# Returned expert rows joined inside the next program, rstd in three spans, normalising on ScalarE

### Which function is being tuned?

```python
def _layernorm(x, axis=-1, eps=1e-05):
    m = jnp.mean(x, axis=axis, keepdims=True)
    v = jnp.var(x, axis=axis, keepdims=True)
    return (x - m) / jnp.sqrt(v + eps)

def _L1_gnn_ref(x, adj, kernel, bias, beta):
    scale = jnp.reciprocal(jnp.sum(adj, axis=1) + beta)
    agg = adj @ x + beta[:, None] * x
    return scale[:, None] * agg @ kernel + bias

def _L1_ffn_ref(x, Wr, W1s, b1s, W2s, b2s, W1p, b1p, W2p, b2p):
    shared = gelu(x @ W1s + b1s) @ W2s + b2s
    rw = jax.nn.softmax(x @ Wr, axis=-1)
    topw, topi = jax.lax.top_k(rw, K)
    ...
    return shared + routed

x = x + _L0_gnn_ref(_layernorm(x), ..., adj, 1)        # attention over the edges of adj
x = x + _L0_ffn_ref(_layernorm(x)[None], ...)[0]       # 8 experts, 2 for each token
x = x + _L1_gnn_ref(_layernorm(x), adj, kernel, bias, beta)
x = x + _L1_ffn_ref(_layernorm(x)[None], ...)[0]       # a shared expert, and 2 of 8
```

### What does the change do?

- The first experts' returned rows are no longer added at the end of the first program. The second program begins with all 16 loads of them, each group into its own buffer (in space that the second experts' weights take later), and `v_combine` of the 8 groups stands between the first steps of the aggregate on VectorE.
- The norm ahead of the aggregate is done in three spans of groups (0 to 1, 2 to 4, 5 to 7) in place of once over all 32 tiles; ScalarE normalises, with scale rstd and bias -mean*rstd. VectorE's order and TensorE's in the first 8 chunks are written out.
- The kernel, beta and bias of the aggregate are loaded in the first program.
- The splits of both biases go from GpSimd (four instructions) to one on ScalarE and one on VectorE, in both programs.
- In the second routing ScalarE normalises, and the steps stand farther apart in chunks: TensorE turns at 6 instead of 3, logits at 8 instead of 5, ranks at 11 instead of 8, choices on VectorE at 10 instead of 9.
- The second experts' returned rows are loaded at once and added between dense units 4 to 13; a group is stored when both its additions and its dense units are done.

```diff
+    def sp_got(self, sp):
+
         y = self.y_tok.rearrange("(k p t) f -> p k t f", k=2, p=P)
-        for k in range(2):
-            sp.dma_start(self.got[:, n % 2, k, :, :], y[:, k, g * TPG:(g + 1) * TPG, :]).then_inc(self.s_got[n % 2].sem, 16)
+        for g in range(NG):
+            for k in range(2):
+                sp.dma_start(self.got[g][:, k, :, :], y[:, k, g * TPG:(g + 1) * TPG, :]).then_inc(self.s_got[g].sem, 16)
...
-    def pool_biases(self, pool):
-
-        nc, G = self.core.nc, self.core.G
-        after(pool, self.s_b2, 32)
-        after(pool, self.s_const, 2)
-        G.link(nc.gpsimd.tensor_scalar(self.b2f[:, :, :], self.b2f[:, :, :], SC, None, ALU.mult))
-        G.link(nc.gpsimd.tensor_copy(self.b2h[:, :, :], self.b2f[:, :, :]))
-        G.link(nc.gpsimd.tensor_scalar(self.b2h[:, :, :], self.b2h[:, :, :], self.low2[:, 0:1], None, ALU.mult))
-        nc.gpsimd.tensor_tensor(self.b2s[:, :, :], self.b2f[:, :, :], self.b2h[:, :, :], ALU.subtract).then_inc(self.s_bias.sem, 1)
+    def a_biases(self, act):
+
+        after(act, self.s_b2, 32)
+        after(act, self.s_const, 2)
+        self.core.nc.scalar.activation(self.b2h[:, :, :], self.b2f[:, :, :], ACT.Copy, scale=self.low2[:, 0:1]).then_inc(self.s_bh.sem, 1)
+
+    def v_biases(self, dve):
+
+        after(dve, self.s_bh, 1)
+        self.core.nc.vector.scalar_tensor_tensor(out=self.b2s[:, :, :], in0=self.b2f[:, :, :], scalar=SC, in1=self.b2h[:, :, :],
+                                                 op0=ALU.mult, op1=ALU.subtract).then_inc(self.s_bias.sem, 1)
...
+    def a_normalise(self, act, i, a):
...
+        for t in range(a * TPG, (a + 1) * TPG):
+            ins = nc.scalar.activation(self.xs[:, t, :], self.core.x[:, i * BT + t, :], ACT.Identity, bias=self.shift[:, t:t + 1],
+                                       scale=self.rstd[:, t:t + 1])
+        ins.then_inc(self.s_xs.sem, 1)
...
+                for g, k in adds.get(n - UNITS, ()):
+                    self.v_add(dve, g, k, n - UNITS + 1)
...
+    def v_combine(self, dve, g):
+
+        core, x = self.core, self.core.x
+        after(dve, self.s_got[g], 32)
         for k in range(2):
-            ins = nc.vector.tensor_tensor(tiles(x, g), tiles(x, g), self.got[:, n % 2, k, :, :], ALU.add)
...
+            core.V.link(core.nc.vector.tensor_tensor(tiles(x, g), tiles(x, g), self.got[g][:, k, :, :], ALU.add))
+        dve.sem_inc(self.s_joined.sem, 1)
+        core.stats_of_group(g)
...
-                for g in range(NG):
-                    moe.v_combine(dve, g, g, True)
                 V.wait()
...
+    SPANS = ((0, 2), (2, 5), (5, NG))
     TURNS = (19, 35, 51)
     WEIGHTS = 4
+    ADDS = {4: ((0, 0),), 5: ((0, 1),), 6: ((1, 0),), 7: ((1, 1),), 8: ((2, 0),), 9: ((2, 1),), 10: ((3, 0), (3, 1)),
+            11: ((4, 0), (4, 1)), 12: ((5, 0), (5, 1)), 13: ((6, 0), (6, 1), (7, 0), (7, 1))}
...
             @block.vector
...
                 part(0)
-                for g in range(NG):
-                    if g + 1 < NG:
-                        normalise(g + 1)
-                    lo(g)
-                    if g:
-                        lo_y(g - 1)
-                        part(g)
-                lo_y(NG - 1)
+                first_moe.v_combine(dve, 0)
+                first_moe.v_combine(dve, 1)
+                spread(0)
+                part(1)
+                rooted(0)
+                first_moe.v_combine(dve, 2)
+                lo(0)
+                first_moe.v_combine(dve, 3)
+                lo(1)
+                first_moe.v_combine(dve, 4)
+                spread(1)
+                part(2)
+                rooted(1)
+                lo_y(0)
...
             @block.tensor
...
+                for n in range(NQ, NC):
                     for i, b in enumerate(TURNS):
-                        if n == b + 3:
+                        if n == b + 6:
                             moe.p_turn(pe, i)
-                        if n == b + 5:
+                        if n == b + 8:
                             moe.p_logits(pe, i)
-                        if n == b + 8:
+                        if n == b + 11:
                             moe.p_rank(pe, i)
                     chunk(n)
```

More of the change, by code:

```diff
@@ L329, in __init__, with returned_to @@
         self.s_ys = [sem(f"unit_scattered{r}", 16 * UT * in_ring[r]) for r in range(XR)]
-        self.s_got = [sem(f"y_loaded{b}", 32 * NG // 2) for b in range(2)]
-        self.s_res, self.s_out = sem("group_combined", NG), sem("stored", 16 * NG if stored else 0)
+        self.s_got = [sem(f"y_loaded{g}", 32) for g in range(NG)]
+        self.s_joined = sem("both_returns_added", 0 if shared else NG)
+        self.s_res, self.s_out = sem("group_combined", NG if shared else 0), sem("stored", 16 * NG if stored else 0)
     def xr_of(self, i):
         return self.xr[1][:, i - 1] if i else self.xr[0][:, 0]
+    def returned_to(self, areas):
+        self.got = [a[:, k * 2 * GW:(k + 1) * 2 * GW].rearrange("p (k t f) -> p k t f", k=2, t=TPG)
+                    for a in areas for k in range(a.shape[1] // (2 * GW))]
     def sp_small(self, sp, wg_d, bg_d, b1_d):
@@ L399, in sp_units, with sp_scattered @@
                 self.sp_pads(sp)
[L401 to L407, removed]
+    def sp_scattered(self, sp):
+        for r in range(XR):
+            after(sp, self.s_ys[r], len(range(r, UNITS, XR)) * UT * 16)
+    def sp_got(self, sp):
         y = self.y_tok.rearrange("(k p t) f -> p k t f", k=2, p=P)
[L409 to L410 removed]
+        for g in range(NG):
+            for k in range(2):
+                sp.dma_start(self.got[g][:, k, :, :], y[:, k, g * TPG:(g + 1) * TPG, :]).then_inc(self.s_got[g].sem, 16)
     def pool_constants(self, pool):
@@ L795, in v_dense, with v_units @@
                                        in1=self.core.x[:, t, :], op0=ALU.mult, op1=ALU.add).then_inc(self.s_add.sem, 1)
-    def v_units(self, dve, n0, n1):
+    def v_units(self, dve, n0, n1, adds={}):
         if n0 == 0:
@@ L1129, in _ @@
                     sp.dma_start(core.columns(n), io["adj"][n]).then_inc(core.s_ahead[n], 16)
+                sp.dma_start(core.kernel[:, :], io["L1_gnn_kernel"]).then_inc(core.s_par, 16)
+                sp.dma_start(core.beta[:, :], io["L1_gnn_beta"]).then_inc(core.s_par, 16)
+                for h in range(2):
+                    sp.dma_start(core.bias[h:h + 1, :], io["L1_gnn_bias"][None, :]).then_inc(core.s_bias, 16)
                 moe.sp_units(sp)
-                for g in range(NG):
-                    moe.sp_got(sp, g, g)
+                moe.sp_scattered(sp)
             @block.gpsimd
@@ L1634, in aggregate_and_experts @@
         low = Arena(al[:, :, :, :].rearrange("p r j i -> p (r j i)").bitcast(F8))
-        homes = {"b2f": first, "xt": Arena(turned[:, :]), "xg": rows, "xgt": rows, "hh": rows, "hl": high, "h32": high, "yo": low,
-                 "got": Arena(more[:, :, :].rearrange("p j i -> p (j i)").bitcast(F8))}
+        held = Arena(weights[:, :])
+        homes = {"b2f": first, "xt": Arena(turned[:, :]), "xg": rows, "xgt": rows, "hh": rows, "hl": high, "h32": high, "yo": low, "w1": held, "w2": held}
+        returns = [core.wide[:, :, :].rearrange("p t f -> p (t f)"),
+                   core.bytes[:, :, :, :].rearrange("p s j i -> p (s j i)").bitcast(F32)]
         moe = Experts(core, c, "b", 1, False, True, banks, x_rows, y_tok, homes)
+        moe.returned_to(returns)
+        first_moe.returned_to([weights[:, 0:NG * 2 * GW * 4].bitcast(F32)])
         E = moe.E
@@ L1659, in _ @@
             def _(sp):
[L1660 to L1663, removed]
+                first_moe.sp_got(sp)
                 sp.dma_start(columns[4], io["adj"][4]).then_inc(core.s_ahead[4], 16)
@@ L1705, in _, with root @@
             def _(act):
+                def root(i):
+                    a, b = (g * TPG for g in SPANS[i])
+                    act.wait_ge(core.s_rec, i + 2)
+                    nc.scalar.activation(core.rstd[:, a:b], core.rtmp[:, a:b], ACT.Sqrt).then_inc(core.s_root, 1)
                 def hi(g):
+                    act.wait_ge(s_shift, [g < b for a, b in SPANS].index(True) + 1)
+                    if g >= 2:
+                        act.wait_ge(s_h, g - 1)
+                        act.wait_ge(s_l, g - 1)
+                    for k in range(TPG):
+                        t = g * TPG + k
+                        ins = nc.scalar.activation(xs(g)[:, k, :], x[:, t, :], ACT.Identity, bias=core.veps[:, t:t + 1],
+                                                   scale=core.rstd[:, t:t + 1])
+                    ins.then_inc(s_n, 1)
                     act.wait_ge(s_n, g + 1)
@@ L1736, in part @@
                     nc.scalar.activation(ah[:, n % RING], columns[n % SLOTS][:, 0:CV], ACT.Copy).then_inc(s_ah, 1)
-                part(0)
-                core.rstd_scalar(NORM)
-                hi(0)
-                for g in range(NG):
-                    if g + 1 < NG:
[L1743 to L1749, removed]
```

(146 more changed lines are left out.)

99 lines of the change are left out of this document (52 added, 47 removed).

### Where does the old version spend its time?

The page is one execution under the profiler, slowest core; times in us unless marked ns, Lnnn a source line. Parts: engine busy times, 40 slices in busy tenths (PEclk is TensorE's granted clock), DMA queues, the critical chain, the costliest instruction groups (busy, mean ns, idle before and its releaser), DMA issues. The chain is left out here.

```text
span 1285.5 us, 39235 instructions
## 1 busy us (share of the span) xinstructions
PE 1058.4 (82%) x15577; PEld 994.6 (77%) x15577; DVE 988.1 (77%) x2110; ACT 725.8 (56%) x1334; POOL 416.6 (32%) x427
## 2 busy tenths in 40 slices
PE   4389999999999998937899505898987876899991
PEld 4389999999999997935788403798987865688881
DVE  6499888988789887974788576578776776788884
ACT  3477777876768894614566404555553424566650
POOL 3441111110100055367566430000362436666500
PEclk9999999999999999967899855999998896899996
DMA  6578747865176325643322240498886732422105
GB/s 261 180 283 320 280 195 281 330 247 185 35 281 264 84 96 190 238 171 85 113 81 75 73 156 16 168 379 308 337 295 253 270 116 76 118 85 78 57 4 164
DMA packets 61454, 232.17 MB, mean 181 GB/s; under 512 B 11744, under 2 KB 24208, under 8 KB 40412
## 3 DMA queue, kind: packets, MB, share of 16 engines
q1 hardware_dynamic: 52188, 212.72, 46.4%
q0 software_dynamic: 9088, 16.94, 3.9%
HBM read 206.09 MB, written 25.35 MB: 180 GB/s over the span
## 5 line engine op out<-in xcount | busy, mean ns | idle before, releaser
L1328 PE MATMUL banks<-rowops,bytes 128*128 128x130 f16 (+1 forms) x8192 | 476.3, 220 | 35.6 <-DVE bytes L1439 35.6
L1328 PEld LDWEIGHTS banks<-rowops,bytes 128*128 128x128 fp8e4 x8192 | 473.4, 98 | 37.4 <-issue 27.7
L1214 ACT ACTIVATE pos<-f1g,col_steep 128x512 fp8e4<-128x512 f32 x512 | 321.1, 712 | 51.9 <-DVE bytes L1433 51.7
L1927 PE MATMUL banksb<-row_bytes,ah 128*128 128x129 f16 x1536 | 146.0, 226 | 3.8 <-DVE al L1812 3.8
L1927 PE MATMUL banksb<-row_bytes,al 128*128 128x129 f16 x768 | 141.1, 223 | 0.0
L734 ACT ACTIVATE ah<-banksb,b1b 128x256 f32<-128x256 f32 x220 | 92.3, 471 | 67.7 <-PE banksb L832 67.2
L1927 PEld LDWEIGHTS banksb<-row_bytes,ah 128*128 128x128 f16 x1536 | 125.0, 100 | 5.5 <-DVE al L1812 4.3
L1161 POOL TENSOR_TENSOR vd<-wide,col_wd 128x512 f32<-128x512 f32 x16 | 20.8, 1300 | 233.1 <-DVE wide L1487 186.2
L848 PE MATMUL banksb<-w2b,row_bytes 128*128 (+1 forms) x880 | 94.5, 223 | 0.4 <-DVE ah L779 0.4
L473 POOL DMA_INDIRECT y_tok<-rowops,adj x78 | 80.1, 1027 | 44.8 <-ACT rowops L747 30.4
L473 POOL DMA_INDIRECT y_tok<-al,row_bytes x78 | 79.8, 1023 | 41.6 <-ACT al L747 25.9
(11 more groups left out here) (376 smaller groups left out, 2023.3 us busy)
## 6 DMA issues: line engine op xcount, KB each, us to landing
adj<-in_adj SPq DMA_DIRECT2D x70, 1024.0 KB, 5.8
x<-in_adj SPq DMA_DIRECT2D x26, 1024.0 KB, 7.0
wide<-in_adj SPq DMA_DIRECT2D x26, 1024.0 KB
bytes<-in_adj SPq DMA_DIRECT2D x26, 1024.0 KB, 5.7
more_columns<-in_adj SPq DMA_DIRECT2D x12, 1024.0 KB, 5.9
adj<-x_rows SPq DMA_DIRECT2D x39, 130.0 KB, 2.2
row_bytes<-x_rows SPq DMA_DIRECT2D x39, 130.0 KB, 2.2
wfb<-in_L_ffn_W SPq DMA_DIRECT2D x18, 256.0 KB, 6.1
```

What stands on the lines that cost most here:

```text
L1214: ins = nc.scalar.activation(pos[:, n % 2, i, :], f1g[:, kg % 2, :], ACT.Sigmoid, bias=steep[:, jt:jt + 1], scale=STEEP, saturate=False)
L1328: mm = nc.tensor.matmul(sums_of(kg, t, o), m[:, n % RING, j, t * P:(t + 1) * P], operand(k, q, j, o, h), start=first, stop=last, skip_grou ...
L1927: mm = nc.tensor.matmul(sums[g % 2][t], a[:, n % RING, j, t * P:(t + 1) * P], ry[:, q * CJ + j, h, :], start=False, stop=(q == NQ - 1 and ...
```

### How fast was the old version?

| what | value |
|---|---|
| median of 3 runs | 1282.43 us (1281.01 to 1288.12) |
| the profiled execution's own time | 1287.68 us |
| its span | 1285.5 us |
| mean granted TensorE clock | 0.918 |
| busy share: PE, DVE, ACT, POOL | 82%, 77%, 56%, 32% |
| the first experts' last indirect DMA issued by GpSimd | 728.96 us, 0.98 us |
| last addition of returned rows in the first program | from 753.50 us, 1.42 us for two |
| second program's first instruction | 756.44 us |
| GpSimd's split of b2 (L445 to L448) | 763.51 to 773.53 us |
| first turn of nodes on PE | 774.60 us |
| first chunk's first matmuls (L1920) | 798.86 us, 1.83 us |
| the same matmuls at 837.58 us | 0.95 us |
| DVE work of half an expert unit (L777 and L779) | 479 and 695 ns |
| one addition of returned rows at the end (L902) | 0.70 us |

### Did it help?

Run time went down by 4.9%.

The changed kernel takes 1221.8 us at the median (1217.59 to 1222.89, four runs), the kernel before 1283.53 us on the same chip. The ratio is 0.9509 with a 95% interval of 0.9473 to 0.9545: 62 us, or 4.9%, less. The profiled execution of after took 1222.07 us (span 1220.3 us), that of before 1287.68 us (span 1285.5 us), so in the traces the difference is 65.2 us. Busy shares after: PE 86%, DVE 79%, ACT 61%, POOL 32%; mean granted clock 0.943.

What follows compares the result with a forecast made beforehand. The prediction took VectorE to bound the first chunks, and TensorE and VectorE both to be mostly busy while chunks stream. Its terms, 30 + 8 + 14 = 52 us, gave 1230 us, with a range of 1210 to 1250 us.

Steps and rivals of the forecast that it cites:

- the seam: Between first experts' end and the aggregate's first chunks: loading all rows at once was to bring the eighth chunk 30 us sooner.
- the term that was put lowest: While chunks stream in the second routing: later turns, logits and ranks, and normalising off VectorE, were to give 8 us.
- The step that failed: In the streaming stretch: later places let TensorE pass without waiting and normalising leaves VectorE, 8 us of at most about 35.
- the sum: From first experts' end: first group at about 735 us, first turn at about 748 us, 26 us sooner; eighth chunk 30 us.
- the 18 us of additions: VectorE's additions and statistics for eight groups of returned rows, forecast to lie among the first chunks, where VectorE has room.
- GpSimd's split of the biases: Before the aggregate: the b2 split beside VectorE's normalising, 5.97 us for what takes about 1.1 later, was to go.
- VectorE did not bound the first chunks: In the aggregate's first chunks: VectorE was forecast to bound them, its work adding up to about 57 us from 732 us.
- the first chunks would still run at half clock: At the aggregate's start: TensorE's first chunks were forecast to run still at a granted clock of 0.50.
- The tail: From TensorE's last matmuls to the end: 16 us gained after about 8 us of pushback, less 2 for stores: 14 us.
- the placing between the dense units: At the end: 16 additions of 0.70 us go between dense units, pushing TensorE back about 8 us; 14 us gained.
- The strongest way to the other side: First chunks and end: additions keep TensorE at half clock longer, VectorE delays dense units beyond the tail's gain; 1290 us; slower 0.02.

### Why was the prediction right, and which term was mis-sized?

The time (1221.8 us) lies in the range of 1210 to 1250 us and 8 us under the 1230 us that were forecast. The gain was forecast as 30 us at the seam, 8 us while the matrix streams, 14 us at the end. By the traces it was 31.9, 21.3 and, from chunk 63 on, 12.0 us.

The largest single cause of the outcome is the term that was put lowest. The step that failed said that later places for turns, logits and ranks would give 8 us of at most about 35. The places of the second routing's steps alone, in the kernel before, took 27.4 us off (ratio 0.9787, 0.9753 to 0.9822), and putting them back in the changed kernel cost 26.8 us: 27 of the 62 us. TensorE's program holds the chunks and the steps of the routing in one fixed order. Before, it came to a turn ahead of the third chunk after a batch's start and to a rank ahead of the eighth, while VectorE's parts and choices for them stood behind its work for the fourth and the ninth. TensorE waited 19.7 us in six such places. During a wait no chunk is finished, so no slot comes free for the matrix (the DMA's share of the stretch was 0.79, and 0.89 with the steps apart), and over the stretch TensorE ran at a lower clock (0.93, and 0.99 with the steps apart). The prediction had seen the idle time and the lowered clock, but priced their return at a quarter of what it allowed; no new bound stood behind them.

The same term counted it as a gain that the normalising of the batches leaves VectorE. No run shows that gain. With VectorE normalising and all else as in the changed kernel, chunks 8 to 63 took 181.3 us against 186.1 us, and the whole kernel 1217.76 us against 1221.8 us, which is inside the intervals. But 3.2 of those 4.9 us are TensorE's busy time at a mean clock of 1.00 against 0.98, and a third kernel, in which ScalarE normalises too and the first returned rows are added in the first program, ran the stretch at 1.00 in 182.7 us. So with the steps apart single traces show a loss of 1 to 2 us from normalising on ScalarE, and why the clock fell twice in the changed kernel's stretch stays open. With the steps near it is more: 214.2 us with ScalarE normalising against 207.4 us with VectorE, at a clock of 0.93 in both, and TensorE's waits for the parts of a turn are 18.6 us against 9.8. One instruction over 128x128 takes a median of 480 ns on ScalarE and 342 ns on VectorE, and ScalarE does eight of them for a batch before it goes on to round the next chunk.

The seam came near the forecast, chunk 8 31.9 us sooner for 30 and the first turn of nodes at 749.3 us for 748. Luck has a part in it, as it is not made as the sum had it. The sum counted from the first experts' end as it was; 7.3 of the 31.9 us lie ahead of that, in the first program. From the last scatter to chunk 8 the way got 24.6 us shorter, 86.9 us for 111.5 us. Overlapping the loads and the 18 us of additions with the aggregate's first steps is worth 9.4 us: with the additions put back at the end of the first program the kernel lost no more. GpSimd's split of the biases, which the sum mentioned without a price of its own, is worth 10.8 us: with it put back the kernel lost that, about 4 us in the first program and 4 us at the seam; the rest lies within the comparison's uncertainty.

In the kernel before, the split stood beside VectorE's last steps of the norm and its first normalising:

```profile
763.51 3.11 POOL L445 TENSOR_SCALAR turned<-turned 2x1152 f32<-2x1152 f32 x1 [1.90 <-DMA turned<-in_L_ffn_b]
763.55 3.11 DVE L188 TENSOR_SCALAR rtmp<-rtmp 128x32 f32<-128x32 f32 x1
```

The Trainium skill, "SBUF — State Buffer", section "SBUF: two separate sides", calls the port pair that GpSimd and VectorE share "an **exclusive lock**, not a bandwidth split". The trace agrees with it here: GpSimd's instruction ran from 763.51 us for 3.11 us and VectorE's of 128x32 from 763.55 us for 3.11 us, where its neighbours of that shape took 0.2 us. VectorE's next step took 1.18 us and the first normalising of four tiles 5.97 us, where the later ones take 1.1. An estimate from these rows: 10.3 us for what takes 1.5 without the split, so about 8.8 us lost at the seam of the kernel before. Put back in the changed kernel, the split fell beside other instructions (two pairs of additions, 3.97 us for 1.41 us each) and cost the 4 us above.

Of the 24.6 us that the way from the last scatter to chunk 8 got shorter, 9.3 went with the additions put back and 3.7 with the splits put back. The other 11.6 us were not taken apart by a run. Part of it may be what the split cost the kernel before beyond those 3.7 us. The norm in spans, the new order, ScalarE's normalising there and the parameters loaded ahead (VectorE waited 2.84 us for them before) lie in it too. These are single traces; the three other kernels with this seam took 83.8 to 84.5 us on that way, and against them the whole and both shares are 2 to 3 us larger, and what is left is as much smaller.

Three things in the seam were not as foreseen. The first program ended sooner, 7.3 us in these two traces. Against it, the loads started 10.3 us after the last scatter was issued, since the program closes with a DRAIN on GpSimd that lasted 11.3 us; all other engines had been done by 724.1 us, 7.8 us before the next program began. In the kernel before, and with the additions put back in the first program, the loads started 2.2 and 2.3 us after it and the DRAIN was hidden. And VectorE did not bound the first chunks, as the prediction had it: it was busy 23.4 of the 27.9 us ahead of chunk 0, but from chunk 0 to chunk 8 it was busy 29.9 of 48.7 us and TensorE 44.1. That the first chunks would still run at half clock held for chunk 0 alone: its matmuls took 2.09 us and those of chunk 1 took 1.11 us. From 760 to 780 us the granted clock was 0.85, where before it was 0.50 until 800 us.

The tail was priced well in its sum: 8 us lost in the dense units and 14 us gained in all. The 16 dense additions span 52.3 us for 43.0, 9.3 us more. The end stands 2.5 us behind the last of them in place of 26.2, 23.7 us less: 14.4 us gained. But the placing between the dense units, which the prediction named as what gives it, is the small part: with all additions behind the last dense unit and the loads still early, the kernel took 3.3 us more, with intervals that overlap. The early loads carry the rest: in the kernel before the last additions waited three times for a load, 4.0 to 5.3 us each. Two and a half us of the 14.4 are missing from the 12.0 us above, lost between chunk 63 and the first dense addition (170.9 us for 168.4). The kernel before with the steps apart took 171.9 us there with the tail unchanged, and all others between 170.4 and 174.2 us, so it isn't the tail's doing; its cause stays open.

The strongest way to the other side, that the additions keep VectorE ahead of every chunk and TensorE stays cold, did not come: VectorE was busy 8.06 of 23 us from 780 to 803 us, and the granted clock there was 0.93.

### What carries over to other kernels?

Where one engine's fixed order of work serves two flows, put each side step behind its producers' places, counted in the other engines' programs and not in time. Here TensorE waited 20 us in all for routing steps that stood too early, and the stretch got 26 us shorter without those waits, since the stream of the matrix and the clock came back too. A small GpSimd instruction over two partitions is not free while VectorE is on the path: it made a VectorE pair of additions take 3.97 us for 1.41. Work moved across the border of two programs meets what it had hidden there, here a GpSimd DRAIN that held the next program back for 7.8 us.

### What did the runs show of the hardware that was not expected?

- GpSimd's DRAIN at the end of a program whose last instructions are indirect DMAs lasted 11.295 and 11.297 us in the traces of after and before, and ended 9.1 us after the last of these DMAs as GpSimd shows them; those of PE, DVE and ACT lasted 0.4 to 0.7 us in the changed kernel. In all five kernels that load the returned rows in the second program, GpSimd's first instruction of that program stands 9.31 us after the end of its last indirect DMA.
- Two VectorE additions of 128x512 took 3.97 us beside a GpSimd instruction of 2x1152 and 1.41 us without one.
- Normalising a tile of 128x128 took a median of 480 ns on ScalarE (scale and bias) and 342 ns on VectorE (mean and rstd).
